# A message-passing kernel whose first edge stage goes from single bf16-split steps to pairs of float32r-split steps

## What was changed

Two consecutive steps now always lie in the same node tile and are handled as a pair: 176 pairs, 352 steps, so both edge stages have 22 groups of 16 steps. Edge features, their weights and the target table are held as two float32r parts instead of three bf16 parts, so a step has four products instead of six. The segment sum of the two steps of a pair goes into one PSUM tile by two fp32 matmuls and is added to `agg` once; the second edge stage does the same with its messages. One-hots are made and turned four steps at a time. To make room in SBUF, node features are loaded again in the node stage, and the edge type mask is made after the first edge stage.

```diff
+PU = U // 2
-STEPS = -(-(-(-E // P) + NT) // GU) * GU
+PAIRS = (E + (2 * P - 1) * NT) // (2 * P)
+STEPS = -(-2 * PAIRS // GU) * GU
...
-        m.w1e = sb(l0_edges, "w1e", [P, 2, HID], BF16)
-        m.B = sb(l0_edges, "B", [P, NT, 3, HID], BF16)
+        m.w1e = sb(l0_edges, "w1e", [P, 2, HID], F32R)
+        m.B = sb(l0_edges, "B", [P, NT, 2, HID], F32R)
...
-            ep = sb(ctx, "ep", [P, 3, 2, CE * P], BF16)
-            oh = sb(ctx, "oh0", [P, 8, P])
-            ohT = sb(ctx, "ohT0", [P, 4, P], BF16)
-            hb = sb(ctx, "hb", [P, 4, HID])
-            pt = psum(ctx, "pt", [P, 2, 512])
-            pz = psum(ctx, "pz", [P, 2, HID])
+            ep = sb(ctx, "ep", [P, 2, CE * P], F32R)
+            oh = sb(ctx, "oh0", [P, U, P], F32R)
+            ohT = sb(ctx, "ohT0", [P, 8, P], F32R)
+            hb = sb(ctx, "hb", [P, 2, 2, HID])
+            pt = psum(ctx, "pt", [P, 2, 4, P])
+            pz = psum(ctx, "pz", [P, 4, HID])
...
+                    def one_hots(it, k):
+                        if k == 4:
                             prepare(it + 1)
+                        if k % 2:
+                            return
+                        wait_pair(dve, p_made, it, k, ago=PU - 1)
+                        dve.tensor_tensor(oh[:, 2 * k:2 * k + 4, :], m.iota[:, :].unsqueeze(1).to_broadcast([P, 4, P]),
+                                          m.dl[:, bass.ds(it * U + 2 * k, 4)].unsqueeze(2).to_broadcast([P, 4, P]),
                                           ALU.is_equal).then_inc(oh_made, 1)
+                    def add_rows(it, k):
+                        wait_pair(dve, z_made, it, k)
+                        for j in (2 * k, 2 * k + 1):
+                            dve.wait_ge(g_in[j % GR], (it * 2 + j // GR + 1) * 16)
+                        at = 2 * k % GR
+                        dve.tensor_tensor(G[:, at:at + 2, :], pz[:, k % 2 * 2:k % 2 * 2 + 2, :], G[:, at:at + 2, :], ALU.add
+                                          ).then_inc(z_summed, 1)
...
+                    def low_of_edges(it, c):
+                        dve.wait_ge(e_high, it * (U // CE) + (c + 1))
+                        dve.tensor_tensor(ep[ED:P, c % 2, :], chunk_of(c)[ED:P, :], ep[ED:P, c % 2, :], ALU.subtract
                                           ).then_inc(e_split, 1)
...
+                    run_skewed(dve, [(one_hots, 0), (accumulate, 5), (add_rows, 2), (split_next, 0)])
...
+                    def copy_turned(it, k):
+                        if k % 2:
+                            return
+                        for i in range(4):
+                            j = 2 * k + i
+                            if i == 0:
+                                act.wait_ge(turned, it * (U // 4) + (k // 2 + 1))
+                                wait_pair(act, z_made, it, k, ago=3)
+                            last = nc.scalar.activation(ohT[:, j % 8, :], pt[:, k // 2 % 2, i, :], ACT.Copy,
+                                                        accum_out=m.degs[:, bass.ds(it * U + j, 1)])
+                        last.then_inc(ohT_made, 1)
+                    def relu(it, k):
+                        at = 2 * k % GR
+                        wait_pair(act, z_summed, it, k)
+                        wait_pair(act, p_made, it, k, ago=2)
+                        nc.scalar.activation(hb[:, k % 2, :, :], G[:, at:at + 2, :], ACT.Relu).then_inc(h_made, 1)
+                    def high_of_edges(it, c):
...
+                        if not isinstance(it, int) or it * PU + (c - 1) * 2 > 0:
+                            act.wait_ge(z_made, it * PU + (c - 1) * 2)
+                        nc.scalar.activation(ep[:, c % 2, :], chunk_of(c), ACT.Copy).then_inc(e_high, 1)
+                    def split_next(it, k):
+                        if k % 2 == 0:
+                            high_of_edges(it, k // 2 + 1)
...
                     run_skewed(act, [(copy_turned, 1), (relu, 3), (split_next, 0)])
...
+                        for i in range(4):
+                            last = pe.transpose(pt[:, k // 2 % 2, i, :], oh[:, 2 * k + i, :].bitcast(F32), m.ident[:, :])
+                        last.then_inc(turned, 1)
...
+                        wait_pair(pe, z_summed, it, k, ago=2)
+                        pe.wait_ge(e_split, it * (U // CE) + (k // 2 + 1))
+                        pe.wait_ge(ohT_made, it * (U // 4) + (k // 2 + 1))
                         Bn = m.B[:, bass.ds(nt, 1), :, :].rearrange("p o k n -> p (o k) n")
-                        for k in range(3):
-                            last = mm(pz[:, j % 2, :], ohT[:, j % 4, :], Bn[:, k, :], start=False, stop=(k == 2))
+                        for j in (2 * k, 2 * k + 1):
+                            z = pz[:, j % 4, :]
+                            for w in range(2):
+                                mm(z, ep[:, j // CE % 2, j % CE * P:(j % CE + 1) * P], m.w1e[:, w, :], start=(w == 0), stop=False)
+                            for w in range(2):
+                                last = mm(z, ohT[:, j % 8, :], Bn[:, w, :], start=False, stop=(w == 1))
                         last.then_inc(z_made, 1)
...
-                        mm(pp[:, j % 2, :], oh[:, j % 8, :], hb[:, j % 4, :], start=True, stop=True).then_inc(p_made, 1)
+                        for i in range(2):
+                            last = mm(pp[:, k % 2, :], oh[:, 2 * k + i, :].bitcast(F32), hb[:, k % 2, i, :],
+                                      start=(i == 0), stop=(i == 1))
+                        last.then_inc(p_made, 1)
...
                     run_skewed(pe, [(turn, 1), (preact, 2), (segsum, 4)])
...
+                    sp.dma_start(m.xTs[:, :, :], xT.rearrange("(c p) n -> p c n", p=P)).then_inc(xT_in, 16)
...
-                            dve.tensor_tensor(a, a, pw[:, j % 2, 0:ROW], ALU.add).then_inc(s["accumulated"], 1)
+                            dve.tensor_tensor(a, a, pw[:, j // 2 % 2, 0:ROW], ALU.add).then_inc(s["accumulated"], 1)
...
-                            if prev and j:
-                                accumulate(j - 1)
+                            if prev and j and j % 2 == 0:
+                                accumulate(j - 2)
...
-                            mm(pw[:, j % 2, 0:ROW], ohf[:, 1 - b, j, :], G[:, 1 - b, j, :], start=True, stop=True).then_inc(s["summed"], 1)
+                            last = mm(pw[:, j // 2 % 2, 0:ROW], ohf[:, 1 - b, j, :], G[:, 1 - b, j, :], start=(j % 2 == 0), stop=(j % 2 == 1))
+                            if j % 2:
+                                last.then_inc(s["summed"], 1)
```

More of the change, by code:

```diff
@@ L9 @@
 BF16 = mybir.dt.bfloat16
+F32R = mybir.dt.float32r
 ALU = mybir.AluOpType
@@ L28 @@
 CE = 4
-EP = E + 192
+EP = E + 320
 CNT = -(-E // P)
@@ L51, with wait_pair @@
     pass
-def wait_step(eng, sem, it, j, ago=0):
-    v = it * U + (j + 1 - ago)
+def wait_pair(eng, sem, it, k, ago=0):
+    v = it * PU + (k + 1 - ago)
     if not isinstance(v, int) or v > 0:
@@ L63, in body @@
     def body(it):
-        for j in range(U):
+        for k in range(PU):
             for f, lag in stages:
-                if j >= lag:
-                    f(it, j - lag)
+                if k >= lag:
+                    f(it, k - lag)
                 elif not isinstance(it, int):
-                    f(it - 1, j - lag + U)
+                    f(it - 1, k - lag + PU)
     body(0)
@@ L72, in run_skewed @@
         body(it)
-    for j in range(max(lag for _, lag in stages)):
+    for k in range(max(lag for _, lag in stages)):
         for f, lag in stages:
-            if j < lag:
-                f(ITERS - 1, j - lag + U)
+            if k < lag:
+                f(ITERS - 1, k - lag + PU)
 def load_row(eng, regs, row, it):
@@ L326, in gnn_kernel @@
         l0_edges = whole.enter_context(ExitStack())
-        m.w1e = sb(l0_edges, "w1e", [P, 2, HID], BF16)
-        m.B = sb(l0_edges, "B", [P, NT, 3, HID], BF16)
+        m.w1e = sb(l0_edges, "w1e", [P, 2, HID], F32R)
+        m.B = sb(l0_edges, "B", [P, NT, 2, HID], F32R)
         meta_b = sb(l0_edges, "meta_b", [P, U, 4], I32)
         ef = sb(l0_edges, "ef", [P, U, P])
-        meta_in = [sem(l0_edges, f"meta_in{j}") for j in range(U)]
-        ef_in = [sem(l0_edges, f"ef_in{j}") for j in range(U)]
+        meta_in = [sem(l0_edges, f"meta_in{k}") for k in range(PU)]
+        ef_in = [sem(l0_edges, f"ef_in{k}") for k in range(PU)]
         with ExitStack() as ctx:
+            xT0 = sb(ctx, "xT0", [P, 2, NP])
             w1 = sb(ctx, "w1", [P, 4, HID])
             b1b = sb(ctx, "b1b", [P, HID])
-            w1f = sb(ctx, "w1f", [P, 2, HID])
-            w1p = sb(ctx, "w1p", [P, 3, HID], BF16)
+            w1f = sb(ctx, "w1f", [P, HID])
             Ab = sb(ctx, "Ab", [P, 2, HID])
@@ L369, in gnn_kernel @@
             pe_step = sem(ctx, "pe_step")
-            split = [sem(ctx, f"split{k}") for k in range(4)]
+            B_high, B_low = sem(ctx, "B_high"), sem(ctx, "B_low")
             A_mm, A_out, B_mm, B_out = (sem(ctx, n) for n in ("A_mm", "A_out", "B_mm", "B_out"))
```

(144 more changed lines are left out.)

109 lines of the change are left out of this document (30 added, 79 removed).

## The program it belongs to

```python
edge_input = jnp.concatenate([node_features[src_idx], node_features[tgt_idx], edge_features], axis=-1)
h = jax.nn.relu(edge_input @ W1 + b1)          # 40000 x 512
messages = h @ W2 + b2
aggregated = jax.ops.segment_sum(messages, tgt_idx, num_segments=NUM_NODES)
g = jax.nn.relu(jnp.concatenate([node_features, aggregated], axis=-1) @ W3 + b3)
node_update = g @ W4 + b4
return node_features + node_update
...
# second layer: attention over the same edges
scores = einsum(h_src, attn_src) + einsum(h_dst, attn_dst)   # then leaky relu
w = jnp.exp(scores - amax[dst])                              # softmax over the edges of a target
out = jax.ops.segment_sum(h_src * w[..., None], dst, num_segments=n)
```

## Baseline

| | before |
|---|---|
| median of 3 | 1893.81 us (1893.0 to 1898.7) |
| profiled execution, span | 1891.5 us |
| PE, PEld busy | 1625.1 us (86%), 951.8 us (50%) |
| DVE, ACT, POOL busy | 1347.0 us (71%), 612.0 us (32%), 683.7 us (36%) |

### Profiler output for the unedited kernel

How to read it: one execution, slowest core, us unless ns; L and a number is a source line. 1 busy time by engine, 2 the same in 40 slices (tenths; PEclk the granted TensorE clock), 3 DMA queues, 4 the chain that set the end, 5 groups by cost and what they waited for, 6 DMA issues and landing times. The chain is left out here.

```text
span 1891.5 us, 38934 instructions
## 1 busy us (share of the span) xinstructions
PE 1625.1 (86%) x8652; PEld 951.8 (50%) x8716; DVE 1347.0 (71%) x3234; ACT 612.0 (32%) x1684; POOL 683.7 (36%) x753
## 2 busy tenths in 40 slices
PE   3979999999999999997999799966777777777771
PEld 1434444444444444443455588854544555445550
DVE  5568888888888888887244422237887787787888
ACT  0544454445544454443122112222212212222210
POOL 2034444444444444441000100027655555555630
PEclk9989999999999999998999889976878677877886
DMA  5245565555555555554200024443322222322341
GB/s 175 92 122 154 140 155 146 139 146 151 141 141 153 145 140 156 145 138 131 76 0 1 1 92 138 138 130 101 93 79 75 78 74 74 82 73 73 86 47 54
DMA packets 177879, 202.12 MB, mean 107 GB/s; under 512 B 68149, under 2 KB 140281, under 8 KB 177273
## 3 DMA queue, kind: packets, MB, share of 16 engines
q0 software_dynamic: 43008, 133.54, 26.0%
q1 hardware_dynamic: 131368, 61.29, 12.1%
q10 hardware_dynamic: 3408, 6.29, 0.9%
HBM read 171.60 MB, written 29.43 MB: 106 GB/s over the span
## 5 line engine op out<-in xcount | busy, mean ns | idle before, releaser
L599 POOL DMA_INDIRECT G<-A_table,ixr x336 | 321.5, 957 | 417.3 <-DVE hb L635 387.1
L1155 POOL DMA_INDIRECT G<-L_table,ixr x336 | 333.9, 994 | 222.7 <-PE pw L1391 137.6
L1391 PE MATMUL pw<-G,ohf 128*128 128x264 f32 x672 | 297.8, 546 | 103.9 <-DVE G L1203 69.8
L740 PE MATMUL pp<-hb,oh 128*128 128x512 f32 x672 | 343.0, 592 | 1.2
L635 DVE TENSOR_TENSOR hb<-pz,G 128x512 f32<-128x512 f32 x336 | 231.9, 690 | 79.4 <-PE pz L734 73.9
L729 PE MATMUL pz<-w1e,ep 128*128 128x512 bf16 x966 | 267.3, 380 | 3.3 <-ACT ohT L680 1.2
L734 PE MATMUL pz<-B,ohT 128*128 x987 | 268.5, 380 | 0.0
L644 DVE TENSOR_TENSOR agg<-agg,pp 128x512 f32 x336 | 228.0, 679 | 18.8 <-issue 15.8
L1391 PEld LDWEIGHTS pw<-G,ohf 128*128 128x128 f32 x672 | 132.8, 245 | 157.7 <-issue 71.7
L685 ACT ACTIVATE hb<-hb 128x512 f32<-128x512 f32 x336 | 208.9, 622 | 3.1 <-DVE hb L635 2.9
L729 PEld LDWEIGHTS pz<-w1e,ep 128*128 128x128 bf16 x1008 | 98.7, 98 | 141.5 <-issue 98.0
(11 more groups left out here) (204 smaller groups left out, 2010.2 us busy)
## 6 DMA issues: line engine op xcount, KB each, us to landing
ef<-in_efT SPq DMA_DIRECT2D x340, 64.0 KB, 3.2
L_table<-row SPq DMA_DIRECT2D x20, 1056.0 KB, 4.6
meta_b<-in_meta SPq DMA_DIRECT2D x352, 2.0 KB, 2.0
G<-A_table,ixr POOLq DMA_INDIRECT x336, 3.4
G<-L_table,ixr POOLq DMA_INDIRECT x336, 2.8
A_table<-Ab ACTq DMA_DIRECT2D x20, 256.0 KB, 2.0
xTs<-in_xT SPq DMA_DIRECT2D x1, 2560.0 KB
xs<-in_x SPq DMA_DIRECT2D x1, 2560.0 KB, 19.3
```

What stands on the lines that cost most here:

```text
L599: pool.indirect_dma_start(G[:, j % GR, :], None, A_dram, bass.IndirectOffsetOnAxis(ap=ixr[:, j:j + 1], axis=0)).then_inc(g_in[j % GR], 16)
L740: mm(pp[:, j % 2, :], oh[:, j % 8, :], hb[:, j % 4, :], start=True, stop=True).then_inc(p_made, 1)
L1155: pool.indirect_dma_start(G[:, b, j, :], None, T_dram, bass.IndirectOffsetOnAxis(ap=ixr[:, b, j:j + 1], axis=0)).then_inc(g_in[b][j], 16)
L1391: mm(pw[:, j % 2, 0:ROW], ohf[:, 1 - b, j, :], G[:, 1 - b, j, :], start=True, stop=True).then_inc(s["summed"], 1)
```

## Expected

TensorE was taken to bound the first edge stage. Terms: -115 (that stage), +22 (copies), -25 (second edge stage), -4 (prologue), +7 (node rows) = -115 us, giving 1780 us, between 1720 and 1850.

## Measured

The kernel now needs 1.4% more time.

| | before | after |
|---|---|---|
| median of 4 | 1894.38 us (1893.0 to 1898.7) | 1920.95 us (1919.03 to 1925.14) |
| ratio | | 1.0142, 95% interval 1.0122 to 1.0161 |
| span of the profiled execution | 1891.5 us | 1917.3 us |

The kernel became 1.4% slower; 6% faster was forecast.

What follows compares the result with a forecast made beforehand.

Steps and rivals of the forecast that it cites:

- TensorE is the bound of the first edge stage, and VectorE stays under it: First edge stage: TensorE busy 497.79 of 500 us before; DVE (VectorE) stays under the new pace, one accumulation serving two steps.
- 644 of TensorE work: First edge stage: 352 steps at 1.83 us instead of 336 at 2.26, so 759 to 644 us, 115 less.
- The clock stays at full speed: First edge stage: TensorE was at full clock before; the sum has no term for a slower clock.
- A float32r product costs what a bf16 one does, 0.215 us: First edge stage: no row prices float32r; four products at the bf16 pitch replace six, a step falling 0.43 us to 1.83.
- The strongest way to the other side: First edge stage: float32r at 0.43 us, step 2.69 us, stage 947, kernel near 2055; no own chance, slower overall 0.13.
- The copies of four turned one-hots come back with 22 us: First edge stage: ScalarE's edge conversion and four copies between pairs make TensorE wait 0.25 us per four steps, 22 us.
- The second edge stage gains 25 us net: Second edge stage: 22 groups for 21 cost 26 us; halved accumulations save 2.3 us a group, 51 us.
- The prologue loses 4 us, the reloaded node rows cost 7: Prologue: about 4 us less splitting. Node stage: some 7 us, by guess, waiting for node rows loaded again.

## Looking back

### Why the prediction was wrong

The forecast was 1780 us, a gain of 115, by shorter TensorE work in the first edge stage. The kernel took 1920.95 us, 1.4% more than before. The main cause: in each 16 steps of the first edge stage VectorE waits 5.4 to 8.5 us for edge metadata, 130 us in all, and the one-hots that TensorE needs are behind that wait in VectorE's order. With the preparation of the next 16 steps moved two pairs later and nothing else changed, the kernel took 1801.86 us, 119 less; with the preparation left alone and GpSimd's index copy moved forward by four gathers, 1801.50 us. Two edits at the two ends of one chain (index copy, metadata load, preparation, one-hots) take away the same time, which shows the chain.

1. *TensorE is the bound of the first edge stage, and VectorE stays under it.* Right before the change, and the step that failed when it was carried over to the kernel after: the forecast gave the stage 666 us (644 of TensorE work and 22 of waiting), and it took 826. VectorE's work did stay under TensorE's, at 456 us against 727; what cost was a wait in VectorE's order. The forecast priced the work of TensorE, VectorE and ScalarE in a pair, and put the wait for the next metadata at nothing without a reason. Before the change the preparation came 19.1 us after the index copy that frees the metadata buffer; in the kernel after VectorE is ready for it 1.8 us after that copy. In the trace of the kernel after the copy runs at 493.67 us, eight loads are issued to 498.6, and the last lands at about 501.2, 7.5 us after the copy. The preparation moved from the twelfth of 16 steps to the fifth of 8 pairs, so from step 11 to step 8 counted from 0; three steps are 6.8 us at the old 2.26 us a step. The other 10 us or so are that the copy itself comes later. Two things in the code fit that: the copy stands in GpSimd's order behind gathers, and the ring of gathered rows now becomes free only after ScalarE's relu of a pair, and no longer after VectorE's addition of a step. No run puts that release back, so its share is argued and not shown.

2. *The clock stays at full speed* was assumed without being said. The holes are mostly about 3.7 us without TensorE work. Soon after TensorE took up its work behind such a hole the granted clock fell (0.54 over the eight products from 503.28 to 506.64 us, which took 0.42 us each, as at 1.2 GHz), and it was back at 1.00 from 507.4 us on, as at 2.4 GHz (products at 0.23 us). Over the stage it was 0.95, and 1.00 without the holes. Of the 119 us, 84 were idle TensorE and 35 the same 2464 matmul records run slower.

3. *A float32r product costs what a bf16 one does, 0.215 us.* Nearly: with a weight load before each, float32r products follow each other at 0.233 us and bf16 ones at 0.216. With bf16 tiles in place of float32r, and the preparation later in both, the kernel was 33 us faster, 1768.76 us. This term was missing from the sum. The strongest way to the other side in the forecast, float32r at fp32's 0.43 us a record and 2055 us, did not happen: the kernel ended on that side for another reason. (By the forecast's own terms that case comes to about 2080 us: the stage grows by 188 us, and the other terms cancel.) The Trainium skill, "TensorE: Matmul & The Clock Gate", in "Weight-path perf modes — Fast Weight Load (FWL) and DoubleRow", says that fast weight load is on for 128 weights when the input type is not FP32. The loads here, 98 ns for bf16, 188 ns for float32r and 190 ns for the fp32 segment sum, agree with it if float32r counts as FP32.

4. *The copies of four turned one-hots come back with 22 us.* Right mechanism, somewhat low. With the edge conversion put behind the copies on ScalarE, and the preparation later in both, the kernel took 1768.58 us, 33 less; TensorE was then busy in 460.00 of 460 us. The forecast's own arithmetic for the stage's TensorE work, 644 us, plus 119 for the metadata and 33 for the copies leaves 30 of the measured 826 us, close to the 33 that the bf16 tiles gave back. The reordered copies and the bf16 tiles were not run together, so that their gains add is argued, not shown.

5. *The second edge stage gains 25 us net.* Right in direction, somewhat low. From the first to the last group's scan it is 548.0 against 515.1 us, with one group more. A group of 16 steps went from 27.4 us (the forecast counted 26.4) to 24.5, 2.9 less where 2.3 was counted, of 3.4 us of VectorE additions taken out. That the halved additions are the cause is read from the traces; no run changes them alone.

6. *The prologue loses 4 us, the reloaded node rows cost 7.* The prologue became 5.5 us shorter. The reload cost nothing: from the node stage's first transpose to the first product of its folded weights (W2 times W3) it was 16.7 us before and 16.9 after, since VectorE's sums of degrees take 11 us there anyway. From that transpose to the second layer's first product the time grew by 3.2 us. Most of it fits the type mask, 3.23 us of VectorE, which moved from between the steps to a place where TensorE waits behind it: its wait ahead of that product grew from 6.9 to 9.8 us.

The sum of what was forecast, 115 us less, came close for a kernel whose metadata comes in time: that kernel took 1801.86 us, 92 less than the kernel before the change, which took 1893.69 us beside it. Part of that closeness is luck, as two errors cancel in part: the first edge stage took 707 us where 666 were forecast, 41 more by points 3 and 4, and the rest of the kernel gained about 35 us where 22 were counted. For the kernel as it stood the sum was wrong.

### What to carry to other kernels

When a change regroups steps, walk through every buffer that is filled once per round, not only those that the change resizes: note who frees it, when the refill is issued, when it lands, and at which instruction of an engine that works in order it is asked for. Busy shares did not show this one: the refill was eight loads of 4 KB, and VectorE was busy in 456 of the stage's 826 us. A wait at the front of an engine's order costs what stands behind it, so ask whether the waiting instruction can go later, or what would free its buffer earlier; here each was an edit of a few lines and worth 119 us.

### What the runs showed of the hardware

- A float32r matmul of 128x512 is one record of about 396 ns and follows the last one after 0.233 us, against 379 ns and 0.216 us in bf16; its weight load takes 188 ns instead of 98. The fp32 matmul beside it needs two records at 0.43 us.
- A hole of 3.7 us in TensorE's work was followed by 3.4 us of products at about half the rate (0.42 us each, granted clock 0.54), so the holes cost some 40% more than their length (35 us of clock on 84 us of holes).
- SyncE took 4.45 us to issue eight loads of 4 KB, 0.56 us each. The last one landed about 2.6 us after that, so most of the 7.5 us from the index copy to the landed metadata was issue time.
